# Ten of sixteen second-layer products of an expert mixture in three products of parts, with the parts of the activations made by VectorE and GpSimd

**Profiler page.** The page is one execution under the profiler, slowest core; times in us unless marked ns, Lnnn a source line. Parts: engine busy times, 40 slices in busy tenths (PEclk is TensorE's granted clock), DMA queues, the critical chain, the costliest instruction groups (busy, mean ns, idle before and its releaser), DMA issues. The chain is left out here.

```text
span 581.8 us, 6579 instructions; the slowest of 8 cores (577.5 to 581.8 us)
## 1 busy us (share of the span) xinstructions
PE 506.2 (87%) x2000; PEld 289.2 (50%) x2000; DVE 441.7 (76%) x533; ACT 392.8 (68%) x676; POOL 310.8 (53%) x222
## 2 busy tenths in 40 slices
PE   7897979989998889899889998888579999999835
PEld 4543534545554344454444444443246777776833
DVE  3538889898988999999999999999982624534413
ACT  3455884796787769589778769797256677746404
POOL 0205599489974976886884898698413001000002
PEclk8997999999998999999999999999989999999968
DMA  8519062115506104300600600510006910000031
GB/s 225 148 43 250 1 168 64 76 52 125 196 0 169 56 1 124 101 0 26 200 0 24 201 1 4 167 73 1 1 1 198 317 64 0 1 1 0 19 93 55
DMA packets 13987, 47.21 MB, mean 81 GB/s; under 512 B 1703, under 2 KB 5868, under 8 KB 13440
## 3 DMA queue, kind: packets, MB, share of 16 engines
q1 hardware_dynamic: 12382, 45.38, 26.5%
q10 hardware_dynamic: 1570, 1.41, 0.8%
HBM read 44.73 MB, written 2.06 MB: 80 GB/s over the span
## 5 line engine op out<-in xcount | busy, mean ns | idle before, releaser
L1828 POOL TENSOR_TENSOR mb_rings<-scan 128x788 f32<-128x788 f32 x127 | 226.1, 1800 | 42.9 <-DVE mb_rings L1921 25.7
L1921 DVE TENSOR_TENSOR_SCAN mb_rings<-mb_ps,mb_rings 128x788 f32<-128x788 f32 x106 | 189.9, 1791 | 14.1 <-ACT mb_ps L1643 7.7
L1465 PE MATMUL mb_ps<-mb_rings,ident 128*128 128x394 f32 x512 | 194.5, 502 | 5.7 <-ACT mb_ps L1673 5.7
L1643 ACT ACTIVATE mb_ps<-scan,neg_a 128x394 f32<-128x394 f32 x212 | 116.9, 583 | 73.2 <-DVE mb_rings L1921 70.4
L1932 DVE TENSOR_TENSOR mb_rings<-mb_rings,mb_ps 128x788 f32<-128x788 f32 x128 | 121.5, 950 | 8.6 <-PE mb_ps L1456 3.9
L1465 PEld LDWEIGHTS mb_ps<-mb_rings,ident 128*128 128x128 f32 x512 | 95.9, 194 | 59.1 <-issue 12.5
L1456 PE MATMUL mb_ps<-mb_bc,sel 96*128 96x394 bf16 x128 | 43.5, 339 | 40.3 <-DVE mb_rings L1932 40.1
L1456 PEld LDWEIGHTS mb_ps<-mb_bc,sel 96*128 96x128 bf16 x128 | 12.4, 97 | 92.2 <-DVE mb_rings L1932 82.7
L1921 DVE TENSOR_TENSOR_SCAN mb_rings<-scan,mb_rings 128x788 f32<-128x788 f32 x22 | 52.4, 2381 | 0.5 <-POOL mb_rings L1828 0.5
L1229 PE MATMUL mb_conv_ps<-mb_rings,mw 128*128 128x394 f32 x128 | 51.8, 493 | 0.0
L1247 ACT ACTIVATE mb_rings<-mb_ps,cols 128x394 f32<-128x394 f32 x64 | 35.8, 591 | 20.0 <-PE mb_ps L1194 19.9
(11 more groups left out here) (316 smaller groups left out, 757.0 us busy)
## 6 DMA issues: line engine op xcount, KB each, us to landing
scan<-b_rows SPq DMA_DIRECT2D x31, 788.0 KB, 6.8
scan<-in_modes_w SPq DMA_DIRECT2D x4, 2048.0 KB
late_pix<-in_pixels SPq DMA_DIRECT2D x2, 1176.0 KB, 9.8
mw<-in_moe_w SPq DMA_DIRECT2D x2, 1024.0 KB
tk_pix<-in_pixels SPq DMA_DIRECT2D x2, 588.0 KB, 10.6
out<-fi_res SPq DMA_DIRECT2D x4, 197.0 KB, 3.4
tk_pix<-in_pixels SPq DMA_DIRECT2D x2, 392.0 KB, 8.1
scan<-b_rows SPq DMA_DIRECT2D x1, 591.0 KB, 4.0
```

The source lines that it names most:

```text
L1465: mm = nc.tensor.matmul(y_ps[:, half, 0:T], S.ident[:], hc[:, k % RING, half], start=False, stop=(k == NS - 1), skip_group_check=(n + d > 0))
L1643: return nc.scalar.activation(out, dt[:, d, half], ACT.Exp, scale=S.neg_a[:, d, half, k:k + 1])
L1828: nc.gpsimd.tensor_tensor(db[:, k % RING], dtx[:, d], bs[:, k].unsqueeze(1).to_broadcast([P, 2, T]), ALU.mult).then_inc(s.db.sem, 1)
L1921: nc.vector.tensor_tensor_scan(hst[:, k % RING].rearrange("q h t -> q (h t)"), decays.place(S, (n, d, k)), db[:, k % RING].rearrange("q h ...
```

**Starting point.**

- time, median of 3 runs: 584.12 us (583.74 to 584.53)
- profiled execution: its time, and its span on the slowest core: 583.64 us, 581.8 us
- busy over the span: PE, DVE, ACT, POOL: 506.2, 441.7, 392.8, 310.8 us
- first `up` product starts: 440.56 us
- GpSimd's last work ahead of its first step ends: 441.3 us
- first `down` product starts, last ends: 446.4, 537.0 us
- granted TensorE clock in each 10 us from 430 to 550 us: 1.00

**Task.**

```python
def _L0_ffn_ref(x, router_w, W1, b1, W2, b2):        # x: [64, 197, 128], 6 experts of 341 hidden rows
    expert_weights = ...                             # [64, 6], from a router over the image's mean token
    h = jax.nn.gelu(jnp.einsum('bsd,edf->ebsf', x, W1) + b1[:, None, None, :], approximate=False)
    out_e = jnp.einsum('ebsf,efd->ebsd', h, W2) + b2[:, None, None, :]
    return jnp.einsum('be,ebsd->bsd', expert_weights, out_e)
```

**Change tried.** The second weights get a high part (`w2h`, by ScalarE during the last scan unit) and a low part (`w2l`, by GpSimd ahead of its first step, in the place of the raw weights) for ten of the sixteen chunks. For these chunks VectorE copies the GELU's result, after scaling where there is any, to a high part `gh`; GpSimd subtracts it from the result to make the low part `gl`; and `down` is three products of parts. The chunks at places 4 to 7, 14 and 15 go down whole, as before.

```diff
+WHOLE = (4, 5, 6, 7, 14, 15)
+SPLIT_COLUMNS = ((0, 8), (14, 16))
+SPLIT_W2, SPLIT_X = (8, 11), 14
...
+    def split_w2_act(act, part):
+        act.wait_ge(S.experts_loaded, 16 * EXPERT_LOADS)
+        at = slice(SPLIT_COLUMNS[part][0] * D, SPLIT_COLUMNS[part][1] * D)
+        nc.scalar.activation(w2h[:, at], S.mw2[:, at], ACT.Copy).then_inc(s.w2_high.sem, 1)
+
+    def split_w2_pool(pool):
+        for part, (first, end) in enumerate(SPLIT_COLUMNS):
+            at = slice(first * D, end * D)
+            pool.wait_ge(s.w2_high.sem, part + 1)
+            nc.gpsimd.tensor_tensor(w2l[:, at], S.mw2[:, at], w2h[:, at], ALU.subtract).then_inc(s.w2_low.sem, 1)
...
             if (n, j) == (0, 0):
                 pe.wait_ge(r.ready.sem, r.ready.at(0))
-                pe.wait_ge(S.experts_loaded, 16 * EXPERT_LOADS)
+                pe.wait_ge(s.w2_low.sem, 2)
...
-        nc.tensor.matmul(out_ps[:, j % 2, 0:T], S.mw2[:, w], g[:, (n * N + i) % HELD], start=(i == first),
-                         stop=(i == final)).then_inc(s.down.sem, 1)
+        if i in WHOLE:
+            wait_ready(pe, n, i)
+            mm = nc.tensor.matmul(out, S.mw2[:, w], g[:, k], start=(i == first), stop=(i == final))
         else:
+            pe.wait_ge(s.low.sem, parts_to(n, i))
+            mm = three(out, w2h[:, w], w2l[:, w], gh[:, k], gl[:, k], i == first, i == final)
+        mm.then_inc(s.down.sem, 1)
...
+    def high(dve, n, i):
+        wait_ready(dve, n, i)
+        k = (n * N + i) % HELD
+        nc.vector.tensor_copy(gh[:, k], g[:, k]).then_inc(s.high.sem, 1)
+
+    def low(pool, n, i):
+        pool.wait_ge(s.high.sem, parts_to(n, i))
+        k = (n * N + i) % HELD
+        nc.gpsimd.tensor_tensor(gl[:, k], g[:, k], gh[:, k], ALU.subtract).then_inc(s.low.sem, 1)
+
     def step_pool(pool, n, i):
+        if i not in WHOLE:
+            low(pool, n, i)
         if i == N // 2 + 2 and n + 1 < S.G:
             split_x_pool(pool, n + 1)
...
         if i >= SCALED_FROM:
             scale(dve, n, i)
+        if i not in WHOLE:
+            high(dve, n, i)
```

More of the change, by code:

```diff
@@ L93 @@
 GROUPS = [(i, i + 1) for i in range(0, SCALED_FROM, 2)] + [(SCALED_FROM, HIDDEN - 1)]
+WHOLE = (4, 5, 6, 7, 14, 15)
+SPLIT_COLUMNS = ((0, 8), (14, 16))
+assert sorted(ORDER[i] for i in WHOLE) == list(range(8, 14))
 COLS = {}
@@ L941 @@
 SPLIT_W1_ACT, SPLIT_W1_POOL = ((6, 1), (6, 2), (6, 4), (6, 14)), ((6, 5), (6, 6), (6, 8), (7, 2))
-SPLIT_X = 14
+SPLIT_W2, SPLIT_X = (8, 11), 14
 ROUTES_PE = {(0, 8): (1, 0), (1, 7): (1, 1), (1, 8): (1, 2), (2, 5): (2, 0), (3, 5): (2, 1), (3, 8): (2, 2)}
@@ L964, in batch_of, with mixture @@
     return next(b for b, (first, count) in enumerate(BATCHES) if first <= n < first + count)
-def mixture(ctx, nc, S, M, rings):
+def mixture(ctx, nc, S, M, rings, rings_at):
     E = Shared()
@@ L975, in sb @@
         return ctx.enter_context(nc.sbuf_tensor(f"ex_{name}", shape, dt))
-    w1h, w1l = M.w1h, S.mw1_low
+    w1h, w2h = M.w1h, M.w2h
+    w1l, w2l = S.mw1_low, S.mw2_low
+    gl, gh = (nc.alloc_sbuf_tensor_at(f"ex_{x}", [P, HELD, T], F32R, offset=rings_at + i * RING * 2 * T * 4)
+              for i, x in enumerate(("gl", "gh")))
     g = rings[:, 2, 0:HELD * T].rearrange("q (k t) -> q k t", t=T)
@@ L986, in mixture @@
     out_ps = M.conv_ps
-    E.s = s = signals(ctx, nc, "ex", w1_high=4, w1_low=4, xh=1, xl=1, up=N, gelu=N, scaled=N - SCALED_FROM, down=N,
-                      added=len(GROUPS) * PAIR)
+    E.s = s = signals(ctx, nc, "ex", w1_high=4, w2_high=2, w1_low=4, w2_low=2, xh=1, xl=1, up=N, gelu=N,
+                      scaled=N - SCALED_FROM, high=N - len(WHOLE), low=N - len(WHOLE), down=N, added=len(GROUPS) * PAIR)
     r = signals(ctx, nc, "rt", logits=1, weighed=1, shifted=1, exp=1, chosen=1, turned=1, copied=1, spread=1, ready=1)
@@ L1175, in split_x_pool, with parts_to, wait_ready @@
             .then_inc(s.xl.sem, 1)
+    def parts_to(n, i):
+        return n * (N - len(WHOLE)) + sum(x not in WHOLE for x in range(i + 1))
+    def wait_ready(eng, n, i):
+        if i >= SCALED_FROM:
+            eng.wait_ge(s.scaled.sem, s.scaled.at(n, i + 1 - SCALED_FROM))
+        else:
+            eng.wait_ge(s.gelu.sem, s.gelu.at(n, i + 1))
     def group_of(i):
@@ L1223, in down @@
                 pe.wait_ge(M.log_f.sem, M.log_f.at(S.G - 1))
-        if i >= SCALED_FROM:
-            pe.wait_ge(s.scaled.sem, s.scaled.at(n, i + 1 - SCALED_FROM))
-        else:
-            pe.wait_ge(s.gelu.sem, s.gelu.at(n, i + 1))
-        w = slice(ORDER[i] * D, (ORDER[i] + 1) * D)
-        nc.tensor.matmul(out_ps[:, j % 2, 0:T], S.mw2[:, w], g[:, (n * N + i) % HELD], start=(i == first),
-                         stop=(i == final)).then_inc(s.down.sem, 1)
+        w = slice(ORDER[i] * D, (ORDER[i] + 1) * D)
+        k = (n * N + i) % HELD
+        out = out_ps[:, j % 2, 0:T]
+        if i in WHOLE:
+            wait_ready(pe, n, i)
+            mm = nc.tensor.matmul(out, S.mw2[:, w], g[:, k], start=(i == first), stop=(i == final))
+        else:
+            pe.wait_ge(s.low.sem, parts_to(n, i))
+            mm = three(out, w2h[:, w], w2l[:, w], gh[:, k], gl[:, k], i == first, i == final)
+        mm.then_inc(s.down.sem, 1)
     def step_pe(pe, n, i):
@@ L1301, in mixture @@
     E.route_first_act, E.route_first_pool, E.routed_first = route_first_act, route_first_pool, routed_first
-    E.split_w1_act, E.split_w1_pool = split_w1_act, split_w1_pool
+    E.split_w1_act, E.split_w1_pool, E.split_w2_act, E.split_w2_pool = (
+        split_w1_act, split_w1_pool, split_w2_act, split_w2_pool)
     E.split_x_act, E.split_x_pool = split_x_act, split_x_pool
@@ L1317, in layers @@
         dt, dtx, bs, da, s, cen, b_in = S.dt, S.dtx, S.bs, S.da, M.s, M.cen, M.b_in
+        rings_at = next_place(nc)
         rings = sb("rings", [P, 3, RING * 2 * T])
@@ L1333, in layers @@
         split_at = next_place(nc)
-        M.w1h = sb("w1h", [P, HIDDEN * D], F32R)
-        sb("late_room", [P, HIDDEN * D])
+        M.w1h, M.w2h = (sb(x, [P, HIDDEN * D], F32R) for x in ("w1h", "w2h"))
         M.xh, M.xl = (sb(x, [P, 2, T], F32R) for x in ("xh", "xl"))
@@ L1347, in layers @@
         extra = late_tokens(ctx, nc, S, M, A, B, yd, gl3, late_h, late_l)
-        E = mixture(ctx, nc, S, M, rings)
+        E = mixture(ctx, nc, S, M, rings, rings_at)
         F = spectrum(ctx, nc, S, M, E)
@@ L1758, in unit @@
                     if not ahead:
-                        if k in ROUTE_ACT:
+                        if k in SPLIT_W2:
+                            E.split_w2_act(act, SPLIT_W2.index(k))
+                        elif k in ROUTE_ACT:
                             E.route_first_act(act, ROUTE_ACT.index(k))
@@ L1901, in _ @@
             norm(LN_X, G - 2)
+            E.split_w2_pool(pool)
             late = {"norm_b": LN_B, "norm_ff": LN_FF, "norm_x": LN_X}
@@ L2339, in vit_tower @@
         S.late_pix = nc.alloc_sbuf_tensor_at("late_pix", [P, CH, TP], F32, offset=next_place(nc))
-        S.mw2 = sb("mw2", [P, HIDDEN * D])
+        S.mw2, S.mw2_low = twice_named(nc, ctx, "mw2", HIDDEN * D)
         S.rw, S.keys, S.pw = sb("rw", [P, NPART]), sb("keys", [B, NPART]), sb("pw", [NPART, EXP * D])
```

**Predicted.** TensorE was taken to set the pace, busy in 116.06 of 120 us. Forty chunks gain 4.8 us, a few VectorE waits cost 0.3 to 1, leaving about 4.2 us of gain: 579.9 us, between 578.4 and 583.0.

**Effect.** Slower: a run takes 0.96% more time than it did.

The changed kernel took 590.47 us (median of 4 runs) against 584.33 us before; the ratio is 1.0096, 95% interval 1.0076 to 1.0115, so it is slower by about 1%.

The account below looks back on a forecast made before the run.

Parts of the forecast that it names:

- The gain of the products: In `down`, three products of parts take 0.54 us against 0.66 to 0.67, giving back 0.12 in each of 40 chunks: 4.8 us.
- a few short waits there should cost 0.3 to 1 us in all: Where scaled chunk, copy and addition meet, VectorE falls one to two microseconds behind, catching up at places 14 and 15.
- What is added lies on engines with room: From about 446 to 537 us, VectorE is busy in 54.65 and GpSimd in 11.93 of 120 us; they take the additions.
- The forecast's own way to a slower kernel: VectorE at places 10 to 13, or slowed GpSimd, uses up the lead: 7.2 us waits, 586.5 us; slower had chance 0.11.
- the six steps by which `down` follows `up`: In the runs of parts, `down` follows its chunk by six steps of 1.09 us, so GpSimd just keeps up.
- the low weights: Before the first `down` at 446.4 us, GpSimd makes 1,280 columns in 3.2 us, ending with the first low part near 445.5.
- the two copies on ScalarE: In the scan ahead of the stage, the two added ScalarE copies should not be felt; no cost.
- A copy: On VectorE, copying 394 columns is estimated at 0.5 us, from 331 ns for 197; forty make 20 us.
- a subtraction: On GpSimd, making a chunk's low part takes 0.98 us, as the like one does; forty make 39 us.

**Why the prediction was wrong.**

The forecast was 579.9 us, a gain of 4.2; the change lost about 5.6 (1.0096 times 582 us).

**The gain of the products: right.** The forecast was that three products of parts take 0.12 us less than one float32 product, 4.8 us over forty chunks. A step, which is the `up` and the `down` of one chunk, did fall from 1.21 to 1.08 us; with the copy and the subtraction both cut to 8 columns the stage was 4.2 us shorter, and the single time 4.7 us shorter.

**The step that failed: "a few short waits there should cost 0.3 to 1 us in all".** TensorE stood idle in nine places for VectorE's additions of `down`'s sums to `h`, 8.6 us in all. Each restart shows another 0.16 us ahead of the first product and 0.10 us behind it, as at 513.19 us, so it comes to 11.0 us. On core 0 the granted clock was 0.83 over 460 to 470 us, with the fall behind the longest wait (2.3 us, until 463.9), and the products there took some 1.5 us longer. Together this is the 12.4 us between the changed kernel's stage (105.0) and that with the copy and the subtraction cut (92.6). The cause of the lower clock is not shown: on the seven other cores the mean in 450 to 465 us was between 0.75 and 0.98, and on one of them the products were slower from 451 us on, ahead of its longest wait (until 460.2).

**Main cause: VectorE stood still while GpSimd subtracted, and so the additions that free `down`'s two output banks came late.** The copies and scalings that meet GpSimd's 1.03 us subtraction end just behind it: 0.37 becomes 1.08 us, 0.55 becomes 1.32. With GpSimd's subtraction alone cut to 8 columns, and all forty copies kept, the kernel took 578.15 us, 0.7% less than before, with no wait of a chunk's product for an addition; VectorE was busy in 58.6 us of the stage instead of 76.2, so 17.6 us were standing still. The Trainium skill has this rule: "SBUF — State Buffer", section "Who interferes with whom", says that VectorE and GpSimd share one pair of memory ports, that whichever of the two starts first holds it for its whole instruction and the other fully blocks, and names copies and scalings in their two-port modes and any with two inputs in SBUF as the VectorE instructions that meet it. The trace agrees: the addition with an input in PSUM kept its 0.74 us, and even a copy of only 8 columns went from 0.17 to 0.88 us.

**"What is added lies on engines with room" was an average over the stage.** VectorE was busy in 54.65 of 120 us, but the rooms did not lie where the work came. While VectorE scales the chunks at places 10 to 13, TensorE takes those at places 4 to 7 down whole; a step is 1.20 us, and an addition is due every second one, 2.40 us. VectorE's own list there (an addition, two scalings, two copies) took 2.39 us with the subtraction cut to 8 columns, which just keeps pace, and 3.10 where GpSimd's split of the next pair's input fell into it, which the slack of two steps bore. With the full subtractions it took 3.48 and 3.89 us, and TensorE waited. The forecast had allowed for the list's own time and left the standing still out.

**The forecast's own way to a slower kernel came near in size, by another path.** It put 7.2 us of waits and 586.5 us on VectorE's work at places 10 to 13, or on "GpSimd slowed beside a busy VectorE", using up the six steps by which `down` follows `up`, with a chance of 0.11 for slower. The waits were 8.6 us, but none was for a part: what came late were the additions, which have two steps of slack and not six. And between the two engines it was mainly the other way round: VectorE stood still for GpSimd.

**It takes the subtractions and a dense list.** Against the kernel before on the same chip, with both cut to 8 columns the time was 4.7 us less (the stage 4.2 less); with full copies alone 4.1 less (3.4 less); with full subtractions alone 1.9 more (2.0 more); with both, the changed kernel, 5.6 more (8.2 more). So in the stage the copies alone cost 0.8 us, the subtractions alone 6.2, and the two together 12.4, more than their sum. Forty subtractions on GpSimd, added to the kernel before, cost nothing (1.0003): its scalings stretched from 331 to 419 ns, but VectorE had idle time behind them. The steps there last 1.21 us throughout and the subtractions 0.85 us instead of 1.06; how much of the difference is due to either was not separated. Nor is it the other engine as such: with the subtractions on VectorE a single execution took 589.64 us, 1.4% more than before. What ran out is VectorE's time between two additions, whoever uses it.

**The other terms held:** the low weights were ready in time (GpSimd's split ended at 444.2 us, the first low part at 445.2, the first `down` started at 446.1), no product ever waited for a low part, and the two copies on ScalarE show no delay of the scan: `up` began between 436 and 441 us on all cores in both, on average at 437.9 us against 438.9 before. A copy takes 0.37 us where nothing holds it (forecast 0.5), a subtraction 1.06 in the mean (forecast 0.98).

**What to carry to other kernels.**

Before giving GpSimd work beside VectorE, count it twice: once on GpSimd, and once on VectorE, where the copies, the scalings and the forms with both inputs in SBUF stand still for it; then ask in which two or three steps VectorE's in-order list is densest, and what waits at its end, here an addition every second step behind which both output banks are held. An average of 45% busy says nothing about that. Here forty subtractions cost nothing in the kernel before, where VectorE's list had gaps, and 6 us and more in the stage of the changed one. To test it, shrink the one engine's instruction and leave everything else; the difference in the other engine's mean durations is the standing still.

**What the runs showed of the hardware.**

Standing still hits a short instruction as it does a long one: a VectorE copy of 8 columns took 0.17 us alone and 0.88 beside a subtraction of GpSimd. It hit a scaling (two halves 0.55 us, then 1.32), a copy with a change of type (0.37, then 1.08), and, with all operands in SBUF, a tensor_tensor (0.57, then 1.27) and a scalar_tensor_tensor (two halves 0.75, then 1.53), and not the scalar_tensor_tensor that read PSUM (0.74 us either way).

While the spectral weights were loaded, at 278 to 320 GB/s, TensorE's granted clock was 0.81 to 0.86 in 450 to 470 us on the slowest cores of the two kernels that had parts at some of the places only, with TensorE nearly always busy. In the profile of the kernel before it was 1.00 there, under the same loads. The two kernels ran on another chip, and the kernel before ran on that chip with nearly the same mean clock over the whole execution as they (0.969; 0.969 and 0.971), so as far as these means tell, the difference goes with the chip rather than with the kernels; no trace of the kernel before was taken there.
